# Two of sixteen score maxima a unit taken from half sum and half difference of the key halves, with the heads of a group in two row halves

**Profiler page.** How to read it: one execution, slowest core, us unless ns; L and a number is a source line. 1 busy time by engine, 2 the same in 40 slices (tenths; PEclk the granted TensorE clock), 3 DMA queues, 4 the chain that set the end, 5 groups by cost and what they waited for, 6 DMA issues and landing times.

```text
span 354.4 us, 5515 instructions
## 1 busy us (share of the span) xinstructions
PE 329.0 (93%) x1909; PEld 147.1 (42%) x1909; DVE 280.8 (79%) x471; ACT 243.6 (69%) x465; POOL 128.5 (36%) x133
## 2 busy tenths in 40 slices
PE   7998788999989999999999999999998979789796
PEld 3652343222222222222222235339645736447695
DVE  6455998799989999999999443527869987989764
ACT  1575112588878898988889866896579333567694
POOL 5042018999300000000005001300599949994030
PEclk9999996699999999999999999999999969879899
DMA  7936861345340000000000000000000000000011
GB/s 223 312 58 113 141 181 36 67 94 110 66 96 0 1 2 1 2 0 3 0 3 1 3 1 2 0 0 2 0 3 0 1 0 2 0 0 2 1 61 59
DMA packets 14814, 14.57 MB, mean 41 GB/s; under 512 B 4995, under 2 KB 13126, under 8 KB 14598
## 3 DMA queue, kind: packets, MB, share of 16 engines
q1 hardware_dynamic: 12358, 12.09, 14.9%
q10 hardware_dynamic: 2176, 1.64, 1.5%
q0 software_dynamic: 256, 0.52, 0.8%
HBM read 5.78 MB, written 1.05 MB: 19 GB/s over the span
## 4 chain that ended last, share of the span: by engine, by line
PE 59%; SPq 11%; DVE 8%; ACT 8%; POOL 5%; DMA 4%; issue 3%; ACTq 0%; DVEq 0%; POOLq 0%
PE ps L1419 14%; PE ps L1405 12%; SPq L535 8%; PE ps L1547 6%; PE ps L1559 6%; PE ps L1382 5%; DVE mx L1097 3%; POOL pbuf L750 3%; PE ps L1532 3%; PE ps L1591 2%; PE ps L1364 2%; PE ps L1334 2%; DMA parts<-pbuf 2%; DMA pack<-m_rows 1%; ACT ps L931 1%
## 5 line engine op out<-in xcount | busy, mean ns | idle before, releaser
L1097 DVE TENSOR_REDUCE mx<-ps 128x1 f32<-128x1024 f32 x128 | 150.5, 1219 | 10.3 <-PE ps L1382 9.1
L888 ACT ACTIVATE pbuf<-ps 128x512 f32<-128x512 f32 x256 | 135.8, 601 | 28.5 <-PE ps L1405 27.4
L1405 PE MATMUL ps<-pack 64*128 64x512 f16 x256 | 88.2, 389 | 2.7 <-DMA pack<-m_rows 1.4
L1419 PE MATMUL ps<-pbuf,v_slot 128*32 128x512 f32 x512 | 68.8, 611 | 1.2 <-ACT parts L873 1.2
L1405 PEld LDWEIGHTS ps<-pack 64*128 64x128 f16 x256 | 23.3, 95 | 80.3 <-ACT pbuf L888 48.3
L1382 PE MATMUL ps<-pack 64*128 64x512 f16 x128 | 50.2, 396 | 5.6 <-DVE mx L1097 3.6
L1382 PE MATMUL ps<-parts,pack 64*128 64x512 f16 x128 | 50.7, 404 | 0.0
L750 POOL TENSOR_TENSOR pbuf<-wT 128x1024 f32<-128x1024 f32 (+3 forms) x32 | 48.2, 1544 | 4.6 <-ACT wT L960 4.6
L705 POOL COPY v_slot<-v_sb 128x512 f32<-128x512 f32 x8 | 4.8, 612 | 114.3 <-PE ps L1419 91.3
L681 POOL TENSOR_TENSOR rstd<-rstd,minus_half 128x2 f32<-128x2 f32 x16 | 11.4, 713 | 72.9 <-DVE rstd L1016 72.9
L1191 DVE SCALAR_TENSOR_TENSOR pack<-ps,g_unit,pack 128x512 f16<-128x512 f32 (+1 forms) x40 | 24.7, 640 | 15.1 <-ACT pack L943 15.0
(11 more groups left out here) (145 smaller groups left out, 393.5 us busy)
## 6 DMA issues: line engine op xcount, KB each, us to landing
w_nat<-in_L_ffn_w_dram SPq DMA_DIRECT2D x2, 1024.0 KB, 6.5
pack<-pack SPq DMA_DIRECT2D x3, 512.0 KB, 4.9
pack<-pbuf SPq DMA_DIRECT2D x20, 64.0 KB, 3.1
x_res<-in_L_attn_a_x_dram SPq DMA_DIRECT2D x4, 256.0 KB, 4.0
pack<-parts SPq DMA_DIRECT2D x16, 64.0 KB, 2.3
pack<-parts SPq DMA_DIRECT2D x32, 32.0 KB, 2.0
out_dram<-x_res SPq DMA_DIRECT2D x4, 256.0 KB, 2.1
w_nat<-in_L_attn_b_Wqkv_dram ACTq DMA_DIRECT2D x1, 768.0 KB, 5.4
```

The costliest lines, as they stand in the source:

```text
L888: act.activation(pbuf[:, c % 2, j, :], ps[:, b, :], ACT.Exp, scale=scale_reg).then_inc(drained[b], 1)
L1097: dve.tensor_reduce(mx[:, par, k:k + 1], ps[:, b:b + 2, :].rearrange("p b k -> p (b k)"), AX_X, ALU.max) \
L1405: pe.matmul(ps[:, b, :], k_group[0:ROWS, at, j, P * c:P * c + P].rearrange("p g t -> p (g t)"), q_rows[0:ROWS, at, qh, j, :].rearrange("p ...
L1419: ins = pe.matmul(ps[32 * j:32 * j + 32, PV_BANK, :], v_slot[:, qh, c, j, :], pbuf[:, c % 2, j, :], start=(c == 0), stop=(c == TT - 1))
```

**Starting point.**

| what | value |
|---|---|
| median of three runs (lowest, highest) | 354.77 us (350.17, 359.07) |
| profiled execution, its span | 356.2 us, 354.4 us |
| mean granted TensorE clock | 0.957 |
| PE (TensorE) busy | 329.0 us, 93% |
| DVE (VectorE) busy | 280.8 us, 79% |
| ACT (ScalarE) busy | 243.6 us, 69% |
| POOL (GpSimd) busy | 128.5 us, 36% |

**Computes.**

```python
q, k, v = (split(lora_linear(ln(x), W, b, Bm, Am)) for each of q, k, v)   # 16 heads of 16
scores = einsum('bhqd,bhkd->bhqk', q, k) * 16 ** -0.5
out = einsum('bhqk,bhkd->bhqd', softmax(scores), v)
x = x + lora_linear(out, Wo, bo, Bo, Ao)
x = x + ffn(ln(x)); x = x + causal_attention(ln(x)); x = x + ffn(ln(x))   # ffn with ternary weights
```

**Change tried.** Maximum tiles 3 and 11 of a unit (from unit 1 tile 11, from unit 2 both) go another way: one 128-row matmul gives the sum of the scores of the two key halves, another with the sign of the upper rows turned gives their difference; ScalarE writes |difference| to SBUF, and VectorE takes the maximum of half of (sum + |difference|) over 512 elements in one operation. GpSimd makes the queries with signs. ScalarE's |difference| stands ahead of the exp of steps 11 and 27; TensorE's order has the two matmuls of the tile behind the score of that step. Besides, heads 2 and 3 of a group have their score matmuls in the upper row half, heads 0 and 1 in the lower, in the order 0, 2, 1, 3. Keys are placed for that, the landing of the shift is two DMAs and the repetition of a group three, and VectorE's loop over groups is written out.

```diff
+SIGNED = (3, 11)
+
+
+def is_signed(u, k):
+
+    return k in SIGNED and not (isinstance(u, int) and (u == 0 or u == 1 and k < LEAD))
+
+
+def signed_before(u, k):
+
+    return 2 * u - (2 if k == SIGNED[0] else 1) - 1
+
+
+def step_of(k):
+
+    return 3 + 2 * (k - LEAD + (0 if k >= LEAD else FILLS))
+
+
+def tile_of(s):
+
+    c, i = divmod(s, G)
+    return c, (0, 2, 1, 3)[i]
+
+
+def score_rows(j):
+
+    return j // 2
...
+        def key_place(h, r, s):
+
+            own = score_rows(h % G)
+            at = HALF * s if r == own else HALF * own
+            return slice(ROWS * r, ROWS * r + ROWS), slice(at, at + HALF)
...
+                sp.dma_start(k_rows[ROWS:2 * ROWS, G * g:G * g + 2, 0:HALF], k_rows[0:ROWS, G * g:G * g + 2, HALF:T]) \
+                    .then_inc(group_repeated[g], 16)
+                sp.dma_start(k_rows[0:ROWS, G * g + 2:G * g + G, HALF:T], k_rows[ROWS:2 * ROWS, G * g + 2:G * g + G, 0:HALF]) \
...
+                for r in (0, 1):
+                    rows = SHIFT_ROWS[g // 2]
+                    rows = slice(ROWS * r + rows.start, ROWS * r + rows.stop, rows.step)
+                    sp.dma_start(q_rows[rows, g, qh, 2 * r:2 * r + 2, :].rearrange("o h t -> o (h t)"), m_rows[n * r:n * r + n, :])                         .then_inc(shift_landed, 16)
...
+            def give_signs(g):
+
+                if g:
+                    pool.wait_ge(group_repeated[g], 48)
+                else:
+                    pool.wait_ge(second_half_packed, 16 * G)
+                    pool.wait_ge(second_half_repeated, 16)
+                halves = slice(0 if g else 1, 2)
+                pool.tensor_scalar(q_signed[:, g, halves, :, :], q_rows[:, g, halves, 0:G:2, 3 * P:4 * P], sign[:, 0:1], 0.0,
+                                   ALU.mult, ALU.add).then_inc(q_signed_ready, 1)
...
+            def take_distance(u, k):
+
+                b = PAIR_BANKS[k % 2]
+                act.wait_ge(filled[b], base[b] + u * (FILLS // 2) + (k // 2 + 1))
+                act.activation(distance, ps[:, b + 1, :], ACT.Abs).then_inc(distance_ready, 1)
+
+            def exp_unit(g, qh, u, has_after=True):
 
                 for s in range(G, STEPS):
                     if s == SHIFT_AT:
                         copy_shift(u + 1)
                     exp_tile(u, s)
+                    for k in SIGNED:
+                        if s == step_of(k) - 1 and (k >= LEAD or has_after):
+                            take_distance(u + (1 if k >= LEAD else 2), k)
...
             def take_max(u, k, par):
                 b = PAIR_BANKS[k % 2]
+                if is_signed(u, k):
+
+                    dve.wait_ge(distance_ready, u * 2 + (signed_before(0, k) + 1))
+                    dve.tensor_tensor_reduce(distance, ps[:, b, :], distance, scale=0.5, scalar=LOWEST, op0=ALU.add,
+                                             op1=ALU.max, accum_out=mx[:, par, k:k + 1]).then_inc(drained[b], 1)
+                    return
                 dve.wait_ge(filled[b], base[b] + u * (FILLS // 2) + (k // 2 + 1))
                 dve.tensor_reduce(mx[:, par, k:k + 1], ps[:, b:b + 2, :].rearrange("p b k -> p (b k)"), AX_X, ALU.max) \
...
-            with dve.Fori(0, NG - 1) as g:
+            for g in range(NG - 1):
...
-                for n, keys in ((0, k_group[0:ROWS, at, j, 0:HALF]), (1, far_group[ROWS:2 * ROWS, at, j, :])):
+                if is_signed(u, k):
+
+                    pe.wait_ge(q_signed_ready, g + 1)
+                    keys = k_group[:, at, j, HALF * score_rows(j):HALF * score_rows(j) + HALF].rearrange("p g t -> p (g t)")
+                    pe.matmul(ps[:, b + 1, :], q_signed[:, g, qh, SIGNED.index(k), :], keys, start=True, stop=True)
+                    pe.matmul(ps[:, b, :], q_rows[:, g, qh, j, P * qt:P * qt + P], keys, start=True, stop=True) \
+                        .then_inc(filled[b], 1)
+                    return
+                for n in (0, 1):
+                    keys = k_group[ROWS * n:ROWS * n + ROWS, at, j, HALF * score_rows(j):HALF * score_rows(j) + HALF]
                     q = q_rows[ROWS * n:ROWS * n + ROWS, at, qh, j, P * qt:P * qt + P]
                     ins = pe.matmul(ps[:, b + n, :], q.rearrange("p g t -> p (g t)"), keys.rearrange("p g t -> p (g t)"),
...
             def score_tile(g, qh, u, s):
-                c, j = divmod(s, G)
+                c, j = tile_of(s)
                 place = ring_place(s, isinstance(u, int) and u == NU - 1)
                 i = place % len(SCORE_BANKS)
                 b = SCORE_BANKS[i]
                 pe.wait_ge(drained[b], base[b] + u * RING_USES + (ring_fills(place, i) - 1))
                 at = bass.ds(g, 1)
-                pe.matmul(ps[:, b, :], k_group[0:ROWS, at, j, P * c:P * c + P].rearrange("p g t -> p (g t)"),
-                          q_rows[0:ROWS, at, qh, j, :].rearrange("p g t -> p (g t)"), start=True, stop=True) \
+                rows = slice(ROWS * score_rows(j), ROWS * score_rows(j) + ROWS)
+                pe.matmul(ps[:, b, :], k_group[rows, at, j, P * c:P * c + P].rearrange("p g t -> p (g t)"),
+                          q_rows[rows, at, qh, j, :].rearrange("p g t -> p (g t)"), start=True, stop=True) \
```

More of the change, by code:

```diff
@@ L61 @@
 NEG = -1e9
+LOWEST = -3e38
 WQ_EPS = 1e-8
@@ L313, in build @@
         last_halves = parts[:, 2048:8192].bitcast(F16).rearrange("p (m a t) -> p m a t", m=2, a=TWO + 1)
-        k_far = parts[:, 8192:16384].bitcast(F16).rearrange("p (h t) -> p h t", h=H)
+        q_signed = parts[:, 12288:14336].bitcast(F16).rearrange("p (g s n t) -> p g s n t", g=NG, s=2, n=2)
+        distance = parts[:, 14336:15360].bitcast(F32)
         o_un = parts[:, 0:8192].bitcast(F32).rearrange("p (g t) -> p g t", g=NG)
@@ L320, in build @@
         k_group = pack[:, 0:16384].bitcast(F16).rearrange("p (g j t) -> p g j t", g=NG, j=G)
-        far_group = parts[:, 8192:16384].bitcast(F16).rearrange("p (g j t) -> p g j t", g=NG, j=G)
         g_hi = pack[:, 0:16384].bitcast(F16).rearrange("p (k f t) -> p k f t", k=KEPT, f=FC)
@@ L369, in build @@
         exp_scale = sb("exp_scale", [P, 1])
+        sign = sb("sign", [P, 1])
         b1_col = sb("b1_col", [P, FC])
@@ L447, in build @@
         v_slot_ready = sem("v_slot_ready")
+        signs_ready = sem("signs_ready")
+        q_signed_ready = sem("q_signed_ready")
+        distance_ready = sem("distance_ready")
         abs_ready = sem("abs_ready")
@@ L535, in spread, with half_keys, all_keys @@
                 eng.dma_start(rows[ROWS // 2 * i:ROWS // 2 * i + ROWS // 2], terms).then_inc(done, 16)
[L537 to L541, removed]
+        def key_place(h, r, s):
+            own = score_rows(h % G)
+            at = HALF * s if r == own else HALF * own
+            return slice(ROWS * r, ROWS * r + ROWS), slice(at, at + HALF)
+        def half_keys(eng, h, r, s, done):
+            rows, at = key_place(h, r, s)
+            spread(eng, k_rows[rows, h, at], K_, h, slice(HALF * s, HALF * s + HALF), done)
+        def all_keys(eng, h, done):
+            r = score_rows(h % G)
+            spread(eng, k_rows[ROWS * r:ROWS * r + ROWS, h, :], K_, h, slice(0, T), done)
         def queries(eng, h, r, qh, done):
@@ L548, in group_count @@
             return 16 * 3 * G * (1 if g < NG // 2 else TWO)
-        first_half, second_half, whole = slice(0, HALF), slice(HALF, T), slice(0, T)
         def part_is_cut(eng, m, c, s):
@@ L592, in _ @@
             for j in range(G):
-                near_keys(sp, j, first_half, head_packed[j])
+                half_keys(sp, j, 0, 0, head_packed[j])
             part_is_cut(sp, K_, 0, 1)
             for j in range(G):
-                far_keys(sp, j, head_packed[j])
+                half_keys(sp, j, 1, 1, head_packed[j])
             sp.wait_ge(bias_stored, 16 * 2)
@@ L602, in _ @@
             for j in range(G):
-                near_keys(sp, j, second_half, far_keys_packed)
+                half_keys(sp, j, score_rows(j), 1 - score_rows(j), far_keys_packed)
             sp.wait_ge(second_half_packed, 16 * G)
@@ L608, in whole_group @@
                 for h in range(G * g, G * g + G):
-                    near_keys(sp, h, whole, group_packed[g])
+                    all_keys(sp, h, group_packed[g])
                     for qh in (0, 1):
@@ L612, in whole_group @@
                 sp.wait_ge(group_packed[g], group_count(g))
-                sp.dma_start(k_far[ROWS:2 * ROWS, G * g:G * g + G, :], k_rows[0:ROWS, G * g:G * g + G, HALF:T]) \
+                sp.dma_start(k_rows[ROWS:2 * ROWS, G * g:G * g + 2, 0:HALF], k_rows[0:ROWS, G * g:G * g + 2, HALF:T]) \
+                    .then_inc(group_repeated[g], 16)
+                sp.dma_start(k_rows[0:ROWS, G * g + 2:G * g + G, HALF:T], k_rows[ROWS:2 * ROWS, G * g + 2:G * g + G, 0:HALF]) \
                     .then_inc(group_repeated[g], 16)
@@ L628, in land_shift @@
                 n = G * TT // 2
-                sp.dma_start(q_rows[SHIFT_ROWS[g // 2], g, qh, :, :].rearrange("o h t -> o (h t)"),
```

(41 more changed lines are left out.)

**Forecast.** The prediction took a ScalarE-TensorE loop through the three score banks, 2.40 us a round, as the bound. From 354.8 us, 13 us for 13 |difference| tiles less 3 us given back made 365 us, range 355 to 371 us.

**After the run.** The kernel now needs 2.9% more time.

The changed kernel takes 363.42 us (median of ten runs, 360.29 to 365.17) against 354.13 us for the kernel before (ten runs, 350.17 to 359.07). The ratio is 1.0294, with a 95% interval of 1.0247 to 1.0341. The ratios leave out slower executions at a lower granted clock (such as one of 359.14 us at 0.947 against 350.80 us at 0.976), and those of the experiments are to 19 further executions of the kernel before, median 353.23 us (349.64 to 359.14). The profiled execution took 364.59 us, its span was 362.8 us and its mean granted clock 0.962.

A forecast was written before the change was run, and what follows sets the result against it.

The forecast's parts named there:

- What bounds the score pass: Score passes: a ScalarE-TensorE loop through three score banks, once every four exp tiles, 2.40 us a round, 19.2 of 19.7 us.
- The rival: Score passes: the loop only looks closed because TensorE is full; 1 us less in each of seven units, 346 us; over 2% faster 0.13.
- VectorE's saving: VectorE's maximum: two times about half of 1.22 us a unit, not on the loop, only removes a few short waits.
- The cost of a tile: Exp of step 11 or 27: waits for two full-row matmuls and |difference|, about 1.0 us late; 13 tiles, 13 us more.
- What gives some of it back: Short waits for VectorE and overlapped scores beside the last unit's other work: some 3 us back together.
- short waits for VectorE: Score passes: VectorE's saving removes a few of these; part of the some 3 us given back.
- overlap beside the last unit's other work: Last unit: scores overlapped by the row halves; part of the some 3 us given back.
- The sum: Whole kernel: 354.8 + 13 - 3 = 365 us, range 355 to 371 us; slower by over 2% 0.62.

**Why the prediction was right, and where it was off.**

The main cause: ScalarE's |difference| stands in its program ahead of an exp, but the tile that it reads is issued by TensorE behind the score of that same exp, and both follow the product with v. The 13 |difference| operations waited 12.0 us in all, and each then held up a loop that had no slack. With nothing changed but their place, behind that exp, the kernel took 355.0 us instead of 363.4, and they waited 0.0 us.

**What bounds the score pass: right.** The prediction said that TensorE, VectorE and ScalarE all look full, but that the end is set by a loop once every four exp tiles: an exp frees a score bank, that score and the product with v run, the next score follows, and its exp. That is 2.40 us a round in the trace of before. With the heads in two row halves and all maximum tiles plain, TensorE's scores and maximum tiles overlapped more (a score started 0.23 us behind the one before it, with a maximum tile between them, instead of 0.45), and the round stayed at 2.39 us, the unit at 19.67 us against 19.71, the kernel at 352.66 us, ratio 1.0010 (0.9969 to 1.0051). The rival, by which TensorE's own work held the units and the change would give 346 us, has fallen. The Trainium skill, TensorE: Matmul & The Clock Gate, section "The mechanism" under "Packing small matmuls", says that matmuls in different row groups overlap and that matmuls keep their program order. The traces agree with the first, with 0.01 us between the starts of a score and of a maximum tile's matmul in the other row half (165.45 and 165.46 us before, 161.61 and 161.62 us with plain tiles and row halves). The second doesn't hold for the starts in the trace of before: the kernel issues a maximum tile's lower matmul ahead of its upper one, and the records have the upper one at 165.46 and the lower one, in the row half of the score, at 165.68 us. The product with v stood between its two scores in every round read here. The same skill, Perfetto Trace Analysis, section "Identifying the Most-Contended Engine", tells to find the bottleneck by occupancy. Here VectorE had the highest among the engines for which it calls occupancy a fair measure, 97% from 155 us to 185 us. In the changed kernel it was down to 24.69 of 30 us, and the time went up; the measurement decides, and it was a dependency that bound.

**That VectorE's saving isn't on the path: nothing speaks against it.** Its fused maximum took 0.69 us in place of 1.22, it was less busy by 6.4 us in all, and the kernel grew. With |difference| behind the exp, where the loop is barely held up, VectorE was busy for 26.62 us of the 30 us from 155 us on, against 29.18 before, and a unit still took 20.13 us against 19.71. No run has the saving without the new tiles.

**The cost of a tile: right for nine of the 13.** It was put at 1.0 us, 13 times. From unit 2 on, units with two such tiles grew from 19.7 to 21.7 us, the one with a single tile from 20.58 to 21.58 us. The four tiles in units 0 and 1 added less to the span, as told below. The parts were right too: |difference| started 0.96 us behind the start of its score (156.55 and 155.59 us), and the exp behind it 0.50 us later. The operation on ScalarE, 0.60 us, is by itself cheap there: behind the exp it falls mostly into the 0.3 us that ScalarE waits in each round anyway, and a tile costs 0.2 us. The Trainium skill, ScalarE: Activation LUTs, section "Step-by-step: what each stage is for", says that throughput doesn't depend on the function; the trace agrees, with 597 ns for |difference| and 604 ns for exp of the same size.

**What gives some of it back: near in size, half of the source wrong.** The prediction took 3 us off, for short waits for VectorE and for overlap beside the last unit's other work. In the profiled executions it was some 4.7 us: 13 tiles of 1.0 us would make 13, and the spans differ by 8.4. The last unit gave 1.5 us of it (27.97 to 26.49 us), and it gave them too with row halves and plain tiles only (26.49 us), but not with the new tiles and one row half (27.98 us). For waits for VectorE no gain is seen: TensorE's idle time ahead of the maximum matmuls, most of it ended by VectorE, was 5.6 us before (3.6 ended by VectorE) and 5.7 after (5.3). The other 3.2 us lie in units 0 and 1: each has two tiles and grew by 0.4 us instead of 2.0. The prediction named neither place. At the end of unit 1, TensorE waited 1.42 us before for the DMA that lands the next shift, which was issued at 99.91 us, right behind a DMA of 512 KB for a later group. In the changed kernel there was no such wait when the longer unit came to its end. In unit 0 the changed kernel was 1.5 us ahead at the eighth exp, before its first |difference|; the granted clock was 0.50 from 64 to 68 us before and 0.65 in the changed kernel. How much of this is the change and how much the one execution that was profiled isn't shown.

**The sum: right, with errors that offset each other in part.** 365 us was said, which is 10.2 more than the 354.8 it set out from, and 363.4 was measured, 9.3 more than the kernel before. The ratio's interval, 1.0247 to 1.0341, is wholly above 2%. The 13 us rest on a mechanism that the runs show; that the 3 us taken off came near is partly luck.

**What to carry to other kernels.**

When all engines look nearly full, follow one round from release to release before crediting work taken off any of them; the operations whose durations add up to the round's length are the ones that count. When an operation is put into the queue of an engine on that loop, look up where its input stands in the other engine's program order, and put it behind the operation whose input comes earlier; here one position was worth 8.4 us of 363.4. A kernel that already waits for a transfer at some point can give such a loss back there, 1.6 us of it here, and take a gain away.

**What the runs showed that was not expected.**

In three profiled executions the matmul that waits for the landing of the shift at the end of unit 1 starts within 1.1 us, though the waits ahead of it differ. It started at 104.35 us in the kernel before (after 1.42 us of waiting), at 103.72 us with |difference| behind the exp (2.50 us), and at 103.26 us with plain tiles and row halves (2.41 us). In the second case the granted clock fell from 1.00 to 0.50 and stayed there to 109 us, though TensorE was busy again from 103.72 us on; in the kernel before it stayed at 1.00 through the shorter wait. In the third it stayed at 1.00 as well, and no run shows what tells these cases apart.
